# First attention of a fused two-layer kernel: three bias rows loaded once each and spread over the partitions by products with ones

## The diff under test

The key bias, the query bias and the key half of the last keys' bias are loaded as one row of 1536 numbers on a single partition, in one transfer at the head of ScalarE's queue, in place of three loads that fill 128, 128 and 32 partitions. They lie in a part of a tile (probsT) that is used later only. GpSimd sets a row of 128 ones. VectorE centres the key bias on that single partition, ahead of the key weights. TensorE multiplies the ones by a bias row (one row of contraction, 512 columns), which gives the bias on all partitions in a PSUM bank, and ScalarE copies it to SBUF: the key bias ahead of the keys, the query bias after them. The bias of the last keys becomes the first term of their own product, so VectorE only copies that product. TensorE's warming products are 14 ahead of the first spread and 4 behind it, where they were 16. The wait for x moves behind the first key tile.

```diff
-    UB, EB, VB, WARM = 8, 4, KT, 16
+    UB, EB, VB, WARM, WARM_AGAIN = 8, 4, KT, 14, 4
...
+        flat = probsT[0:1, :, :, :, :].rearrange("p a t j s -> p (a t j s)")
+        bk_row, bq_row, bd_row = (flat[:, i * D:(i + 1) * D] for i in range(3))
+        ones_row = flat[:, 3 * D:3 * D + P]
...
         @block.gpsimd
         def _(pool):
+            pool.memset(ones_row, 1.0).then_inc(set_up, 1)
+            pool.wait_ge(set_up, 1)
             pool.memset(head_rows[:, :], 0.0).then_inc(set_up, 1)
...
         @block.scalar
         def _(act):
-            act.dma_start(bk, A["a0_bias"][0:D].partition_broadcast(P)).then_inc(first_in, 16)
+            act.dma_start(flat[:, 0:3 * D], A["a0_bias"][0:3 * D].rearrange("(p n) -> p n", p=1)).then_inc(rows_in, 16)
             act.dma_start(columns[:, :], A["a0_columns"]).then_inc(params_late, 16)
             act.dma_start(dcaT[:, :, :], A["dcaT"]).then_inc(w_d, 16)
-            act.dma_start(bq, A["a0_bias"][D:2 * D].partition_broadcast(P)).then_inc(params_late, 16)
-            act.dma_start(bd[0:DR, :], A["a0_bias"][2 * D:3 * D].partition_broadcast(DR)).then_inc(params_late, 16)
             act.dma_start(pre.g_cols[:, :], A["a1_columns"]).then_inc(pre.g_in, 16)
+
+            def bias_out(out, bank_, product):
+
+                act.wait_ge(small_products, product)
+                act.activation(out, bank_[:, :], ACT.Copy).then_inc(unit_a, 1)
...
+            bias_out(bk, sbank[0], BK)
             square(0, 0)
             square(1, 0)
+            bias_out(bq, sbank[1], BQ)
             take_tokens(0)
...
             def centre_weights():
 
+                dve.wait_ge(rows_in, 16)
+                link(dve.tensor_reduce(nmean[0:1, CT, :], by_head(bk_row), AXX, ALU.add))
+                link(dve.tensor_scalar(nmean[0:1, CT, :], nmean[0:1, CT, :], -1.0 / HD0, None, ALU.mult))
+                dve.tensor_tensor(by_head(bk_row), by_head(bk_row), nmean[0:1, CT, :].unsqueeze(2).broadcast_to([1, H, HD0]), ALU.add).then_inc(wk_centred, 1)
                 dve.wait_ge(w_k, 16)
...
-                dve.wait_ge(first_in, 32)
-                link(dve.tensor_reduce(nmean[:, CT, :], by_head(bk), AXX, ALU.add))
-                link(dve.tensor_scalar(nmean[:, CT, :], nmean[:, CT, :], -1.0 / HD0, None, ALU.mult))
-                link(dve.tensor_tensor(by_head(bk), by_head(bk), nmean[:, CT, :].unsqueeze(2).broadcast_to([P, H, HD0]), ALU.add))
...
+                if b == 0 and k in (0, KT):
+                    dve.wait_ge(unit_a, BQ_OUT if k else BK_OUT)
...
-                dve.tensor_tensor(raw_d, sbank[0][0:DR, :], bd[0:DR, 0:D], ALU.add).then_inc(d_raw, 1)
+                dve.tensor_copy(raw_d, sbank[0][0:DR, :]).then_inc(d_raw, 1)
...
                 unit(k, 0)
                 if k == 0:
+                    dve.wait_ge(first_in, 16)
                     tnorm.begin(dve, link, x_all[:, 0, :])
...
+            def spread(bank_, row):
+
+                pe.matmul(bank_[:, :], ones_row, row, start=True, stop=True).then_inc(small_products, 1)
+
             keep_warm(pe, ptbank, ident, WARM)
             pe.wait_ge(wk_centred, 1)
+            pe.wait_ge(set_up, 1)
+            spread(sbank[0], bk_row)
+            keep_warm(pe, ptbank, ident, WARM_AGAIN)
+            pe.wait_ge(wk_centred, 2)
             pe.wait_ge(pre.ctxT_in[0], 16)
             for t in range(KT):
                 keys(t, 0)
+            spread(sbank[1], bq_row)
             tokens(0)
...
             pe.wait_ge(w_d, 32)
+            pe.matmul(sbank[0][0:DR, :], ones_row[:, 0:DR], bd_row, start=True, stop=False)
             for half in range(2):
                 for c in range(CT):
                     ins = pe.matmul(sbank[half][0:DR, :], dcaT[:, c, :], wd[:, c, half * D:(half + 1) * D],
-                                    start=c == 0, stop=c == CT - 1)
-                ins.then_inc(d_mm, 1)
+                                    start=half == 1 and c == 0, stop=c == CT - 1)
+                ins.then_inc(small_products, 1)
```

More of the change, by code:

```diff
@@ L161, in phase_attention0 @@
         wd, wo = sb("wd", [P, CT, 2 * D]), sb("wo", [P, DT, D])
-        bias = sb("bias", [P, 4 * D])
-        bk, bq, bd, bo = (bias[:, a * D:b * D] for a, b in ((0, 1), (1, 2), (2, 3), (3, 4)))
+        bias = sb("bias", [P, 3 * D])
+        bk, bq, bo = (bias[:, i * D:(i + 1) * D] for i in range(3))
         columns = sb("columns", [P, 6 + 2 * NG])
@@ L190, in phase_attention0 @@
         vd_patch, set_up, params_late = sem("vd_patch"), sem("set_up"), sem("params_late")
-        wk_centred, inverted, kq_steps = sem("wk_centred"), sem("inverted"), sem("kq_steps")
+        rows_in, wk_centred, inverted, kq_steps = sem("rows_in"), sem("wk_centred"), sem("inverted"), sem("kq_steps")
         units, trs, scores, pts, pvs, wos = (sem(n) for n in ("units", "trs", "scores", "pts", "pvs", "wos"))
@@ L198, in phase_attention0 @@
         vlink = sem("vlink")
-        d_mm, d_raw, d_knt, d_kdt = (sem(n) for n in ("d_mm", "d_raw", "d_knt", "d_kdt"))
+        small_products, d_raw, d_knt, d_kdt = (sem(n) for n in ("small_products", "d_raw", "d_knt", "d_kdt"))
+        BK, BQ, D_KEYS, D_VALUES = 1, 2, 3, 4
+        BK_OUT, BQ_OUT, TOKENS_OUT = 1, 2, (3, 4)
         tnorm = TokenNorm(sb, sem, neg_half)
@@ L267, in _ @@
         def _(pool):
+            pool.memset(ones_row, 1.0).then_inc(set_up, 1)
+            pool.wait_ge(set_up, 1)
             pool.memset(head_rows[:, :], 0.0).then_inc(set_up, 1)
             for j in range(G):
-                pool.wait_ge(set_up, 1 + j)
+                pool.wait_ge(set_up, 2 + j)
                 pool.memset(head_rows[HD0 * j:HD0 * j + HD0, j:j + 1], 1.0).then_inc(set_up, 1)
-            pool.wait_ge(set_up, 1 + G)
+            pool.wait_ge(set_up, 2 + G)
             outs = [kn[:, 0, :], kn[:, 1, :], kn[:, 2, :], qn[:, :], kn_d[:, :]]
@@ L485, in last_keys @@
             def last_keys():
-                dve.wait_ge(d_mm, 1)
+                dve.wait_ge(small_products, D_KEYS)
                 dve.wait_ge(centred, 1)
-                dve.tensor_tensor(raw_d, sbank[0][0:DR, :], bd[0:DR, 0:D], ALU.add).then_inc(d_raw, 1)
+                dve.tensor_copy(raw_d, sbank[0][0:DR, :]).then_inc(d_raw, 1)
             def last_values():
-                dve.wait_ge(d_mm, 2)
+                dve.wait_ge(small_products, D_VALUES)
                 dve.tensor_copy(vd[:, :], sbank[1][0:DR, :]).then_inc(d_raw, 1)
@@ L514, in _ @@
                 if k == KT:
-                    dve.wait_ge(params_late, 48)
+                    dve.wait_ge(params_late, 16)
                 unit(k, 0)
                 if k == 0:
+                    dve.wait_ge(first_in, 16)
                     tnorm.begin(dve, link, x_all[:, 0, :])
@@ L609, in q_unit @@
                 if half == 0:
-                    pe.wait_ge(unit_a, b + 1)
+                    pe.wait_ge(unit_a, TOKENS_OUT[b])
                 for t in range(2 * half, 2 * half + 2):
```

## The computation

```python
x = x + xattn0(layernorm(x), ctx, ...)     # the block of the change
x = x + ffn0(layernorm(x), ...)            # selection among 8 adapters
x = x + xattn1(layernorm(x), ctx, ...)
x = x + ffn1(layernorm(x), ...)            # experts

def xattn0(x, y, Wq, bq, Wk, bk, Wv, bv, Wkv_dca, bkv_dca, qn_w, ..., Wo, bo):
    y_dca, y_main = y[:, -16:, :], y[:, :-16, :]
    kv_dca = (y_dca @ Wkv_dca + bkv_dca).reshape(b, 16, 2, H, HD)
    k_dca = ln(kv_dca[:, :, 0], kn_dca_w, kn_dca_b)
    v_dca = kv_dca[:, :, 1]
    q = ln((x @ Wq + bq).reshape(b, s1, H, HD), qn_w, qn_b)
    k = ln((y_main @ Wk + bk) by head, kn_w, kn_b)
    v = (y_main @ Wv + bv) by head
    ctx = softmax(q k^T / sqrt(HD)) v + softmax(q k_dca^T / sqrt(HD)) v_dca
    return ctx @ Wo + bo
```

## Where the time went without the edit

| | before |
|---|---|
| device time, median of 3 runs | 381.16 us (381.02 to 381.33) |
| the profiled execution, device time | 381.88 us |
| its span, slowest core | 380.0 us (cores 375.9 to 380.0) |
| PE busy | 348.4 us, 92% |
| DVE busy | 254.6 us, 67% |
| ACT busy | 203.0 us, 53% |
| POOL busy | 138.1 us, 36% |
| bytes moved | 31.16 MB, mean 82 GB/s |

### Profiler output for the unedited kernel

One profiled execution on the slowest core, in us unless ns is written; L12 is line 12 of the kernel. 1 busy time (PEld: TensorE's weight loads), 2 busy tenths in 40 slices (PEclk: granted clock), 3 DMA queues, 4 the chain that ended last, 5 costly groups with the idle time before them and its releaser, 6 DMA issues. The chain is left out here.

```text
span 380.0 us, 6180 instructions; the slowest of 8 cores (375.9 to 380.0 us)
## 1 busy us (share of the span) xinstructions
PE 348.4 (92%) x2095; PEld 271.9 (72%) x2095; DVE 254.6 (67%) x621; ACT 203.0 (53%) x703; POOL 138.1 (36%) x165
## 2 busy tenths in 40 slices
PE   7698898899979988989999999999997779999996
PEld 6234454555658766878888878888876669999974
DVE  0576899747946876659776686658576267898600
ACT  1024776956855756658566774656343133575300
POOL 1034168599314563314555382223022041600000
PEclk9699999999989999999999999999998999999999
DMA  4982994000000007300810030103089244000000
GB/s 99 318 247 51 271 237 89 0 3 1 2 1 2 1 2 216 116 2 3 272 59 2 0 113 0 55 2 111 3 230 336 85 119 180 1 2 3 0 24 26
DMA packets 17171, 31.16 MB, mean 82 GB/s; under 512 B 4722, under 2 KB 5234, under 8 KB 17140
## 3 DMA queue, kind: packets, MB, share of 16 engines
q1 hardware_dynamic: 16372, 30.13, 27.1%
q10 hardware_dynamic: 768, 0.63, 0.9%
HBM read 30.24 MB, written 0.46 MB: 81 GB/s over the span
## 5 line engine op out<-in xcount | busy, mean ns | idle before, releaser
L942 POOL TENSOR_TENSOR a_msq<-a_msq,a_eps 125x4 f32<-125x4 f32 (+1 forms) x32 | 11.2, 352 | 78.5 <-ACT a_squares L984 78.5
L944 POOL TENSOR_TENSOR a_root<-a_msq,neg_half 125x4 f32<-125x4 f32 (+1 forms) x32 | 38.5, 1202 | 2.5
L984 ACT ACTIVATE a_squares<-a_proj 125x128 bf16<-125x128 f32 (+1 forms) x112 | 29.5, 288 | 8.2 <-PE a_proj L1319 8.2
L1015 ACT ACTIVATE a_probsT_hi<-a_pt 125x336 fp32r<-125x336 f32 x31 | 14.5, 468 | 28.4 <-PE a_m L1319 24.5
L1160 DVE TENSOR_TENSOR a_probsT_lo<-a_pt,a_probsT_hi 125x336 fp32r<-125x336 f32 x31 | 15.5, 500 | 21.2 <-ACT a_probsT_hi L1015 21.2
L984 ACT ACTIVATION_READ_ACCUMULATOR a_squares<-a_proj 125x1 f32 (+1 forms) x112 | 24.4, 220 | 0.0
L1129 DVE TENSOR_TENSOR a_kn<-a_proj,a_root 125x512 f32<-125x512 f32 (+1 forms) x28 | 19.2, 687 | 7.0 <-POOL a_root L944 6.5
L1006 ACT ACTIVATE a_probs<-a_s,a_nmax 112x375 f32<-112x375 f32 x32 | 18.7, 584 | 7.7 <-DVE a_nmax L1148 7.6
L1148 DVE TENSOR_REDUCE a_nmax<-a_s 112x1 f32<-112x375 f32 x32 | 17.3, 541 | 6.2 <-PE a_s L1319 6.1
L660 PEld LDWEIGHTS a_pt<-ident,a_probs 112*125 112x125 f32 x84 | 12.6, 187 | 12.3 <-issue 4.6
L1367 PE MATMUL a_pt<-ident,a_probs 112*125 112x112 f32 x93 | 15.8, 279 | 4.3 <-DVE a_probsT_lo L1160 4.3
(11 more groups left out here) (413 smaller groups left out, 1142.0 us busy)
## 6 DMA issues: line engine op xcount, KB each, us to landing
pre_wq_loaded<-in_L_xattn_Wq SPq DMA_DIRECT2D x4, 1024.0 KB, 9.1
a_wo_loaded<-in_L_xattn_Wo SPq DMA_DIRECT2D x4, 1024.0 KB, 8.9
pre_late_w_gate_loaded<-in_L_ffn_W_gate SPq DMA_DIRECT2D x1, 2752.0 KB, 14.9
pre_late_w_up_loaded<-in_L_ffn_W_up SPq DMA_DIRECT2D x1, 2752.0 KB, 22.0
f_w_down_loaded<-in_L_ffn_W_down SPq DMA_DIRECT2D x1, 2560.0 KB, 11.2
pre_wk_loaded<-in_L_xattn_Wk SPq DMA_DIRECT2D x4, 512.0 KB, 5.9
a_wv<-in_L_xattn_Wv SPq DMA_DIRECT2D x4, 512.0 KB, 4.6
a_wq<-in_L_xattn_Wq SPq DMA_DIRECT2D x1, 1024.0 KB, 13.8
```

What stands on the lines that cost most here:

```text
L944: pool.tensor_tensor(root[0:rows, m % 4, :], msq[0:rows, m % 4, :], neg_half[0:rows, :].broadcast_to([rows, G]), ALU.pow).then_inc(roots, 1)
L984: ins = act.activation(squares[0:rows, m % 4, cols], unit_bank(m)[0:rows, cols], ACT.Square, scale=SCALE, accum_out=msq[0:rows, m % 4, j:j ...
L1015: act.activation(probsT[0][:, :, n % G, :].bitcast(FP32R), pt_bank(n)[0:KR, 0:KT * S].rearrange("p (t s) -> p t s", t=KT), ACT.Copy).then_ ...
```

## Timing with the edit

Run time went down by 0.88%.

The changed kernel takes 378.56 us (median of 5 runs, 377.11 to 379.05) beside 381.25 us for the kernel before; the ratio over all these runs is 0.9912, 95% interval 0.9891 to 0.9933, so 0.7 to 1.1% faster. (In some executions, of either kernel, the cores of one die or of both show a granted clock of 0.83 to 0.93 and the time is some per cent longer; every device time and ratio in this document leaves these out.)

What follows compares the result with a forecast made beforehand. The prediction took one chain from sequence 0's first loads through TensorE to bound the head. Loads 1.6, clock 2.3 and slack 0.3 less added products 1.8 gave 2.4 us, so 378.7 us, range 377.5 to 380.5.

Steps and rivals of the forecast that it cites:

- It is only the clock: Head: the kept clock is the whole gain, the loads give nothing; 378.5 us for the kernel before with 33 warming products.
- it is only the traffic: Head: the earlier loads are the whole gain; 381.3 us for the kernel before with 33 warming products.
- The step on the loads: First loads: without the broadcasts, key weights land 1 us and context 2 us earlier; keys start 1.6 us earlier.
- The step on the clock: Key products: wait under 1 us, full clock expected; twelve key instructions take 5.4 us instead of 7.7, gaining 2.3 us.
- The step on the added products: TensorE behind the keys: two products of two instructions each, query bias and last keys' bias, cost 1.8 us.
- a fall of the clock in one-row products: Head: clock falls there or in the wait, and loads come no earlier; 383.0 us, slower given 0.05.
- The term for the wait on GpSimd: Behind the keys: TensorE's wait, ended by GpSimd's queries at 31.5, has 0.3 us of slack, which returns 0.3 us.

## Afterwards

### Why the prediction was right in its range and sign, and what its sum had wrong

The main cause is outright this: three bias loads that read one row 128 or 32 times over slowed the first loads of the program, and the wait that they made let TensorE's clock fall. With them gone the keys start 2.6 us earlier (9.76 instead of 12.38 us, median core) and run at the full clock (5.4 us instead of 7.9). With the loads put back into the changed kernel, all else left as changed, the first score product started at 37.68 us, as before the change (37.73), where the changed kernel starts it at 33.92.

**Both halves count, and they are of like size.** The prediction summed earlier loads and a kept clock. In the kernel before, with nothing changed but 33 warming products for 16, so that TensorE waited at most 1.5 us ahead of the keys, the keys ran at the full clock and the first score came 1.85 us earlier; the kernel took 380.27 us beside 381.65. In the changed kernel with hardly any warming products, the loads came early but the keys ran at the low clock (7.8 us), and the first score came 1.6 us earlier, net of 2 us of added products; it took 380.06 us beside 381.67. The two add up to 3.4 of the 3.8 us. "It is only the clock" and "it is only the traffic" both fall.

**The step on the loads was mis-sized.** The prediction took the key weights to land 1 us earlier, the context 2 us earlier, and the keys to start 1.6 us earlier. Measured over the eight cores, centring of the weights starts at 5.8 to 6.7 us instead of 9.1 to 9.7, 2.9 us earlier, and the keys start 2.6 us earlier. On five cores they then start as soon as TensorE's own warming products end, but that holds them up little: with hardly any warming products they start at 9.61 instead of 9.76 us. The prediction priced the broadcasts by their share of the DMA engines' time, and they cost more than that. In the kernel before, core 6, between 2 and 9 us, these are the queues (packets, MB, share of 16 engines; q1 is SyncE's, with the key weights and the context, q10 ScalarE's, with the broadcasts):

```profile
q1 hardware_dynamic: 300, 0.57, 30.5%
q10 hardware_dynamic: 236, 0.27, 28.8%
```

For half the bytes the broadcast queue took nearly the same engine time, about twice as much for each byte on this core (over the eight cores between 1.05 and 2.05 times as much, median 1.5). And the engines were not full: the two queues together come to 59% and 0.84 MB. In the changed kernel the same 7 us of core 6 show 74% and 1.29 MB:

```profile
q1 hardware_dynamic: 715, 1.24, 69.5%
q10 hardware_dynamic: 395, 0.05, 4.5%
```

So with the broadcasts in the queue, engine time was taken from the first loads, and the engines stood idle for longer as well. Why either is so is not shown.

**The step on the clock held.** Predicted 2.3 us, measured 2.5 us of key products (7.9 to 5.4 us), or 2.4 us up to the start of the next work (7.75 to 5.3). The 7.7 us that the prediction started from is the median of the eight cores; on the core whose rows it names the keys took 8.1 us. That TensorE would be busy until about 10.4 us, with a wait under 1 us, was right too: its products ran until 9.1 to 10.3 us and the longest wait ahead of the keys was 0.6 us. The Trainium skill, in "TensorE: Matmul & The Clock Gate", on HAM oscillation, says that waits for DMA can bring the engine back to 1.2 GHz, so that the products behind start slow; the trace agrees, with a granted clock of 0.51 behind the 3.9 us wait before, and of 1.00 in the changed kernel.

**The step on the added products was about right in their length and left their kind out of the sum.** Two products with one row of contraction were put at 1.8 us and cost 1.05 and 0.97 us. The prediction named a fall of the clock in one-row products among its risks, together with loads that come no earlier, but its sum gave it nothing, and it counted the first of them as cover for the clock. The runs show the clock falling behind them. In the changed kernel the spread of the query bias is followed by short transposes and a 0.7 us wait, and on the slowest core the clock fell to 0.50 there: query products in 5.35 us instead of 3.66, first score at 36.09 us where the other seven had it by 33.96. In the three kernels with that spread behind the keys (the change, few warming products, loads put back), 6 of 24 cores ran their queries low; in four that don't have it there (the kernel before, the one with 33 warming products, and two with the spread moved ahead of the keys), none of 32. With the spread moved ahead, the fall moved too: 5 of 8 cores ran their keys low, and with identity products behind the two spreads and no wait at all, 6 of 8. These are counts of one execution each, and what in a one-row product lets the clock fall stays open. Moving the spread gave nothing measurable: the ratios were 0.9924 and 0.9910 beside 0.9912 for the change.

**The term for the wait on GpSimd was too small.** The prediction gave the stage of values and transposes 0.3 us back, the length of its one wait. From the first value product to the first score it took 9.02 us before and 8.37 us after on every core, 0.65 us less.

**Why the sum came out all the same.** The forecast was 2.4 us. By the measured terms, 2.6 from the loads, 2.4 from the clock and 0.65 from the transposes less 2.0 of added products, the head gains 3.65 us, and the median core does reach its first score 3.8 us earlier. The time of the slowest core fell by 2.7 us in the medians and by 3.3 us (span 380.0 to 376.7) in the profiled executions. The slowest core before reached its first score at 38.24 us and took 341.8 us from there to the end; the slowest after is the one core in eight that pays the low clock in its queries, with 36.09 and 340.7 us. So 2.1 of the 3.3 us came at the head and the rest behind it, where the granted clock falls again on some cores, near 110 and 290 us before and near 60, 106 and 287 us after. Cores of the changed kernel, with a stretch of core 1 and then the same of core 4:

```profile
core 1: 375.4 us, clock 0.991
core 3: 376.7 us, clock 0.991
core 4: 372.5 us, clock 0.998
...
106.00:109.40 3.40, 3.40 (x23) 3.19 (x20) 2.73 (x8) 3.26 (x6) 1.84 (x3) 0.50 0.02 5
...
106.00:109.40 3.40, 3.40 (x28) 3.15 (x26) 2.63 (x7) 2.71 (x5) 2.32 (x6) 1.00 0.00 0
```

Core 1 had no fall at the head and two behind it, and took 341.5 us from its first score to the end; core 4 had none anywhere and took 339.2. So without the fall in core 3's queries the slowest core would still have been one of 375.4 us: that fall cost the time about 1.3 us in this execution. That the total landed near the forecast is in part luck: load and transpose terms too small by 1.0 and 0.35 us, and falls of the clock that were not in the sum, at the head and behind it, partly cancelled. The gain at the head was not eaten up behind it: from the first score to the end, cores without a later fall take 339.6 and 339.7 us before, and 339.1 to 339.3 after.

### What to carry to other kernels

Price the first microseconds twice: a load that delays the first product also idles TensorE, and here the products behind a 3.9 us wait then ran at half rate. A constant row that is needed on all partitions is cheaper loaded once and spread on the chip than read 128 times at the head of the queues; but place the spreading products where a clock fall is cheap, and don't count them as warming products. When the metric is the slowest of eight cores, look at every core's timeline: here seven gained 2.7 to 4.3 us at the head and the eighth 1.8 us, and falls of the clock far behind the head moved single cores by up to some 2 us.

### What the runs showed of the hardware beyond the forecast

- A product with one row of contraction and 512 columns takes at least as long as a full one (1.05 us from its start to the next work, for its two instructions, where two of the twelve key instructions take 0.9 us), and the granted clock fell to 0.50 behind 2.0 us of them with TensorE busy throughout, on six of eight cores. The Trainium skill, in "TensorE: Matmul & The Clock Gate", in the part on the HAM clock gate, says that the clock follows how busy the engine has been. The trace agrees for the waits; behind the one-row products the busy column stood at 2.00 of 2.00 us and the clock fell all the same, so that column alone does not tell.
- The granted clock reads 1.00 from the start of the trace, while the products ran at half rate: in the changed kernel with 6 warming products and none behind the spread, key instructions took 1.06 us each in stretches marked 1.00, on seven of eight cores, where they take 0.59 us at the full clock. Durations decide there.
- With the 6 KB bias row ahead of the broadcasts in ScalarE's queue, the key weights landed at 5.8 to 7.4 us; with a broadcast at its head, at 9.1 to 9.7 us. How much of this is the order and how much the other differences of the two kernels was not tried.
